# A graph attention layer: who writes the step lines, the order of SP's requests, and when x is loaded for the output

## The edit

ScalarE's queue, not SP's, issues the write of the second part of the lines to DRAM, ahead of ScalarE's first step. SP's wait for the step tables moves behind its first two edge loads and the write of the first part of the lines. SP asks for line k + 1 where it asked for line k, so ahead of the edges and attributes of that round. The transposes of the third step's early rows (`ahead(2)`, on TensorE and ScalarE) stand one round later. The loads of x for the output wait, in addition, until the last step's gathered rows are in.

```diff
-            sp.wait_ge(step_in, 64)                      # behind the loads of the step tables
...
             edge_of(1)
             sp.dma_start(line_dram[0:2 * FRONT].rearrange("(p s) c -> p (s c)", s=2),
                          lines[0:FRONT].rearrange("p s h e -> p (s h e)")).then_inc(lines_out, 16)
+            sp.wait_ge(step_in, 64)
             sp.wait_ge(srcf_ok, 1)
             attr_of(0)
             attr_of(1)
             sp.wait_ge(lines_out, 16)
+            line_of(0)
             for k in range(STEPS):
                 if k == 6:
                     sp.wait_ge(more_out, 16)
-                line_of(k)
+                if has(k + 1):
+                    line_of(k + 1)
                 if FIRST <= k + 4 < STEPS:
                     edge_of(k + 4)
                 if k == 0:
-                    sp.dma_start(line_dram[2 * FRONT:STEPS].rearrange("(p s) c -> p (s c)", s=2),
-                                 lines[FRONT:PR].rearrange("p s h e -> p (s h e)")).then_inc(more_out, 16)
                     attr_of(2)
                 if has(k + 3):
                     attr_of(k + 3)
 
+            sp.wait_ge(first_in[(STEPS - 1) % SLOTS], 16 * ((STEPS - 1) // SLOTS + 1))
+            sp.wait_ge(rows_in[(STEPS - 1) % SLOTS], 16 * (WIDE - 1) * ((STEPS - 1) // SLOTS + 1))
             for c in range(CH):
                 b0, b1 = c * CH, min((c + 1) * CH, BLOCKS - 1)
                 sp.wait_ge(msg_ok, STEPS - (STEPS - 1 - c) % SLOTS)
...
             for k in range(-4, STEPS + 1):               # TensorE
                 body(k)
-                if k == -4:
+                if k == -3:
                     ahead(2)
...
+            act.wait_ge(lines_ok, 4)
+            act.wait_ge(edge_set, 1)
+            act.dma_start(line_dram[2 * FRONT:STEPS].rearrange("(p s) c -> p (s c)", s=2),
+                          lines[FRONT:PR].rearrange("p s h e -> p (s h e)")).then_inc(more_out, 16)
             for k in range(-4, STEPS + 1):               # ScalarE
                 body(k)
                 if k == -4:
-                    act.wait_ge(lines_ok, 4)
-                    act.wait_ge(edge_set, 1)
                     edges(2)
                     edges(3)
-                    ahead(2)
                 if k == -3:
                     edges(4)
                     edges(5)
+                    ahead(2)
```

## What the kernel has to compute

```python
hl = x @ Wl.T + bl
hr = x @ Wr.T + br
s = (jnp.take(hl, src, axis=0) + jnp.take(hr, dst, axis=0)) * alpha   # alpha: edge_attr_128
s = jnp.where(s >= 0, s, 0.2 * s)
smax = segment_max(s, dst)                    # for each node and feature
e = jnp.exp(s - jnp.take(smax, dst, axis=0))
att = e / jnp.take(segment_sum(e, dst), dst, axis=0)
msg = jnp.take(x, src, axis=0) * att
out = layernorm(x + segment_sum(msg, dst))
```

## The kernel as it stood

| what | before |
| --- | --- |
| median of 3 runs | 1147.26 us (1146.93 to 1149.15) |
| the profiled execution: its own time | 1149.93 us |
| the profiled execution: its span | 1147.8 us |
| TensorE / VectorE / ScalarE / GpSimd busy | 94% / 93% / 86% / 74% |
| L430, GpSimd's 816 gathers from the table: busy, mean of one, idle ahead of them | 773.8 us, 948 ns, 248.9 us |
| DMA traffic, mean | 185 GB/s |
| mean granted clock of TensorE | 0.98 |

### One profiled run, no edit

One profiled execution on the slowest core, in us unless ns is written; L12 is line 12 of the kernel. 1 busy time (PEld: TensorE's weight loads), 2 busy tenths in 40 slices (PEclk: granted clock), 3 DMA queues, 4 the chain that ended last, 5 costly groups with the idle time before them and its releaser, 6 DMA issues.

```text
span 1147.8 us, 34777 instructions
## 1 busy us (share of the span) xinstructions
PE 1081.4 (94%) x9272; PEld 1020.2 (89%) x9375; DVE 1063.1 (93%) x1466; ACT 992.0 (86%) x2585; POOL 847.0 (74%) x879
## 2 busy tenths in 40 slices
PE   5879999999999999999999999999999999999884
PEld 4879999999999999999999899999999999998763
DVE  5669999999999999999999999999999999999858
ACT  1539999999999999999999899989999999998874
POOL 7777777777777777777777777777777777777572
PEclk8989999999999999999999999999999999999996
DMA  8877666766766666766666666666666666666513
GB/s 199 275 223 207 190 190 188 191 188 188 190 187 192 189 189 188 190 187 191 188 191 186 182 189 186 189 182 189 189 183 183 188 187 185 186 189 186 159 33 112
DMA packets 220747, 212.45 MB, mean 185 GB/s; under 512 B 32784, under 2 KB 193815, under 8 KB 220458
## 3 DMA queue, kind: packets, MB, share of 16 engines
q0 software_dynamic: 40096, 108.97, 34.4%
q1 hardware_dynamic: 179973, 100.84, 31.3%
q10 hardware_dynamic: 493, 0.42, 0.1%
HBM read 199.40 MB, written 11.47 MB: 184 GB/s over the span
## 4 chain that ended last, share of the span: by engine, by line
PE 50%; POOL 27%; issue 11%; DMA 4%; DVE 4%; SPq 2%; ACT 1%; ACTq 0%; POOLq 0%; DVEq 0%
POOL xg L430 27%; PE ps_w L640 18%; PE ps_sT L583 10%; PE ps_u L618 10%; PE ps_z L599 5%; PE ps_u L624 2%; PE ps_q L592 2%; DMA xg<-gather_rows,srcT 2%; PE ps_qT L606 1%; SPq L281 1%; DVE stats L1049 1%; DVE acc L974 1%; DMA acc<-x_in 1%; DMA xg<-dst_in 1%; PE ps_sT L466 0%
## 5 line engine op out<-in xcount | busy, mean ns | idle before, releaser
L430 POOL DMA_INDIRECT xg<-gather_rows,srcT x816 | 773.8, 948 | 248.9 <-issue 235.5
L640 PE MATMUL ps_w<-onehot,ex 128*128 128x128 f32 x3328 | 408.0, 276 | 1.5 <-ACT acc L783 1.5
L640 PEld LDWEIGHTS ps_w<-onehot,ex 128*128 128x128 f32 x3328 | 390.9, 193 | 2.5 <-issue 2.5
L983 DVE TENSOR_TENSOR_SCAN ps_F<-line,B,ps_sT 128x512 f32<-128x512 bf16 x208 | 265.5, 1277 | 6.6 <-issue 4.1
L988 DVE TENSOR_TENSOR_SCAN B<-line,ps_F 128x512 f32<-128x512 bf16 x208 | 253.8, 1220 | 7.2
L618 PE MATMUL ps_u<-right,onehotT 128*128 x1664 | 223.5, 278 | 5.3
L618 PEld LDWEIGHTS ps_u<-right,onehotT 128*128 128x128 f32 x1664 | 210.7, 193 | 19.4
L779 ACT ACTIVATE acc<-ps_w 128x768 f32 x208 | 168.8, 811 | 23.5
L993 DVE TENSOR_TENSOR z<-ps_sT,B 128x512 f32<-128x512 f32 x208 | 143.8, 691 | 7.1
L724 ACT ACTIVATE lift<-v 128x512 f32<-128x512 f32 x208 | 129.6, 623 | 21.9 <-DVE v L1017 21.4
L1009 DVE TENSOR_TENSOR ex<-ps_z,xg 128x512 f32<-128x512 f32 x208 | 141.4, 680 | 6.4 <-ACT ps_z L750 6.4
(11 more groups left out here) (204 smaller groups left out, 1118.0 us busy)
## 6 DMA issues: line engine op xcount, KB each, us to landing
attr<-edge_attr_in SPq DMA_DIRECT2D x832, 64.0 KB
line<-step_lines SPq DMA_DIRECT2D x208, 128.0 KB
xg<-gather_rows,srcT POOLq DMA_INDIRECT x816
gather_rows<-acc SPq DMA_DIRECT2D x12, 512.0 KB, 8.2
edge<-step_lines SPq DMA_DIRECT2D x202, 4.0 KB
acc<-x_in SPq DMA_DIRECT2D x6, 448.0 KB, 7.2
xg<-x_in SPq DMA_DIRECT2D x6, 448.0 KB, 3.8
out<-attr SPq DMA_DIRECT2D x6, 448.0 KB, 3.0
```

What stands on the lines that cost most here:

```text
L430: pool.indirect_dma_start(out=xg[:, k % SLOTS, i, :], out_offset=None, in_=rows_dram, in_offset=bass.IndirectOffsetOnAxis(ap=srcT[:, k * W ...
L640: last = nc.tensor.matmul(columns, ex[:, (k - 1) % 2, c, i, :], onehot[:, (k - 1) % 3, i, :], start=(i == 0), stop=(i == WIDE - 1), skip_g ...
L983: V.tensor_tensor_scan(ps_F[:, :], line[:, k % LINES, 0:GE], ps_sT[:, :], B[:, (k - 1) % 3, GE - 1:GE], ALU.add, ALU.max).then_inc(F_ok, 1)
```

## Measured

About level: a run takes 0.43% less time than it did.

| | before | changed |
| --- | --- | --- |
| median of 6 runs each, same chip | 1148.74 us (1146.93 to 1149.56) | 1142.74 us (1142.19 to 1144.08) |
| ratio changed / before, 95% interval | | 0.9957 (0.9946 to 0.9967) |
| the profiled execution: own time, span | 1149.93 us, 1147.8 us | 1143.21 us, 1141.1 us |

The changed kernel is faster by 0.43% by the ratio, which is 4.9 us of 1148.74; the medians differ by 6.0 us.

What follows compares the result with a forecast made beforehand. The prediction took GpSimd's unbroken gathers (816 times 1.25 us) to bound the long middle, counted the start as little and the held-back x loads as 3 us: 1147.3 - 3 = 1144.3 us, range 1141.8 to 1147.2.

Steps and rivals of the forecast that it cites:

- The start is worth little: Start of the steps: beginning some microseconds earlier only lets the steps catch up with GpSimd's gathers sooner; no size given.
- The last step's rows land by 1081.3, and the addition runs there: End of the steps: with x loads held back, the last addition runs at 1081.3 instead of 1084.07, 2.8 us, taken as 3.
- Everything behind shifts with the last step: Tail after the last step: all of it moves earlier by the same 3 us, 1147.3 to 1144.3 us.
- The strongest way to the other side: Second lines' write in ScalarE's queue delays the overwriting gather; GpSimd's run starts some 5 us later, 1149.5 us; slower 0.06.

## Looking back

### Why the forecast had the cause and the side right, and the size too small

The forecast was 1144.3 us, 3 us below the 1147.3 us that the kernel before had as a median of three runs, in a range of 1141.8 to 1147.2. Measured were 1142.74 us. The kernel before has a median of 1148.74 us over six runs, so the gain is 6.0 us between the medians, and 4.9 us by the ratio.

**The main cause is that the loads of x no longer compete with the gathers of the last steps.** With the new wait alone added to the old kernel, it took 1141.14 us against 1146.5, ratio 0.9953; with everything but that wait, 1146.22 us, ratio 0.9996. With the wait left out and the first three loads cut to a seventh instead (the output then lacks 18 blocks of x), it took 1140.83 us, ratio 0.9961. So it is the size of these loads, in the way of the gathered rows. In the kernel before a gather issued at 1066.93, the last of step 205, needed 6.28 us to release VectorE; in the changed one a gather of step 206 needed 3.63 us. The Trainium skill, "DMA: Bandwidth & Descriptors", section "Queues, rings and completion order", says that each DMA engine takes turns, packet by packet, between the queues that have work for it. The traces fit this: SP's loads and GpSimd's gathers are in different queues, and rows beside the loads came 2.65 us later. The turns themselves, and where on the way the two compete, no run here shows.

**"The start is worth little" held.** The forecast read from the unbroken gathers (816 at 1.25 us, from 55.51 to 1076.96) that GpSimd sets the end of the steps. The changed start let the second step's scan begin 1.55 us earlier, and the first's 1.61 us later, and gave no measurable gain, by the run without the wait. When the first of these gathers was held back by 14.7 us, the kernel took 1155.28 us, 14.1 us above the kernel with the wait alone. TensorE at 94% busy is not the bound.

**"The last step's rows land by 1081.3, and the addition runs there" took the wrong wait.** The forecast moved the last step's addition from 1084.07 to where its rows would land, 4.36 us (a gather in mid-run) behind the start of the last gather. That gave 2.8 us, rounded up to 3. The addition waits for these rows in neither kernel: VectorE is not idle ahead of it, at 1084.07 before or at 1080.07 after. The rows are in sooner than forecast, too: the loads of x, which now wait for them, start at 1079.32, 2.74 us behind the start of the last gather. What was late was step 205's addition, and it came 3.25 us earlier (1069.98 for 1073.23), of which 0.38 us lie in the gathers' own times. From there to the last addition the kernel took 10.84 us before and 10.09 us after. Together the last addition came 4.0 us earlier; that 2.8 was near it is partly luck, since this step reckons from a wait that isn't there.

**"Everything behind shifts with the last step" is the step that failed.** The stretch from the last addition to the request for the last part of x was 13.96 us before and is 11.64 us now, 2.3 us less, and that is the other part of the size. Lines of before, then of the changed kernel:

```profile
1074.53 0.90 PE L599 MATMUL ps_z<-ident,z 128*128 128x128 f32 x4 [2.46 <-DVE ex L1009]
...
1088.26 3.63 PE L640 MATMUL ps_w<-onehot,ex 128*128 128x128 f32 x16 [0.94 <-ACT acc L783]
...
1098.03 0.29 SPq L328 DMA_DIRECT2D xg<-x_in  x1
```

```profile
1083.49 2.02 PE L642 MATMUL ps_w<-onehot,ex 128*128 128x128 f32 x16 [0.94 <-ACT acc L785]
...
1091.71 0.29 SPq L330 DMA_DIRECT2D xg<-x_in  x1
```

In the profile of before, TensorE waited 2.46 us behind the late rows; its granted clock was 0.83 in the 10 us from 1070 (a mixture of its levels of 1.2 and 2.4 GHz), and 0.82 to 0.84 again from 1085 to 1095, where 16 matmuls at 1088.26 took 3.63 us. The changed kernel's took 2.02 us in the same place (1083.49), at a granted clock of 1.00. The Trainium skill, "TensorE: Matmul & The Clock Gate", section "What's actually happening", says that the engine is throttled by default and that activity releases the throttle; the trace agrees in the order of events, the wait first and the slow matmuls behind it.

That the clock is worth those 2.3 us in the timed runs is not shown. Among the profiled executions it looks so: from the start of the last gather to the end of the span they took 70.8 us with late rows and a low clock, 67.9 us with late rows and TensorE kept busy through the wait, which held the clock, and 64.5 us with the change. Yet the median of the kernel with the filled wait was 1144.66 us against 1145.49, ratio 1.0004 (0.9988 to 1.0019). Its runs went from 1142.82 to 1149.09 us, and those of the kernel before beside it from 1142.88 to 1147.9, so one profiled execution doesn't stand for either median. How the 4.9 us are shared between the late rows and the clock stays open.

**The strongest way to the other side did not come, and its danger lay in the other order.** The forecast feared that the write of the second lines, now on ScalarE's queue, would hold up the gather that overwrites them, by some 5 us, and gave 1149.5 us for it (5 us on its 1144.3 are 1149.3). In the changed kernel that gather went out with its usual gap of 0.30 us. It did stand in two profiled executions of the old order, in which SP issued the write: for 3.18 us with the write requested at 63.85, and for 1.26 us with the write requested at 60.73. So the write on ScalarE (51.53) is some insurance; no measured median shows it.

### What to carry to other kernels

When one engine issues without a gap from start to end, add up its run first: as long as it stays without a gap, only what moves its first instruction, or how late its last results are used, can move the end. Bulk loads for the next stage should wait until the last latency-bound transfers of this stage have landed, if there is time for them before their first use; here they started 14 us later, and in the changed kernel's profile no engine of the last stage waits for them. And a tail is not a rigid block: a wait taken away ahead of it may change the clock at which it runs, so read the granted clock of the stretch before it is added as a constant.

### What the runs showed of the hardware

An indirect gather of 128 rows cost GpSimd 0.95 us and a gap of 0.30 us, 816 times over and in all seven traces nearly alike (1.253 us from start to start in two, 1.250 us in five), however much the DMA engines had to do beside it. The competing loads delayed the landing, not the issue; longer gaps stand only where GpSimd's program has a wait: 15.03 us for the gather that was held back, 3.18 and 1.26 us for the write of the lines.

The five traces of the experiments have the same gathers 0.24% quicker, which is 2.5 us over the whole run and as much as half of this change; a mark like "the last gather at 1077" can't be carried from one set of traces to the other.
